# A four-layer graph network on two streams per core: another form of mask, row maximum and normalisation in the first attention layer

**Trace summary.** How to read it: one execution, slowest core, us unless ns; L and a number is a source line. 1 busy time by engine, 2 the same in 40 slices (tenths; PEclk the granted TensorE clock), 3 DMA queues, 4 the chain that set the end, 5 groups by cost and what they waited for, 6 DMA issues and landing times.

```text
span 507.4 us, 7979 instructions; the slowest of 8 cores (494.6 to 507.4 us)
## 1 busy us (share of the span) xinstructions
PE 413.4 (81%) x2830; PEld 252.3 (50%) x2830; DVE 382.2 (75%) x982; ACT 265.3 (52%) x470; POOL 192.6 (38%) x169
## 2 busy tenths in 40 slices
PE   7677897488884768977988888898898989878775
PEld 6224332133333655644755665574575644556464
DVE  3869569986779988289389289469659368689877
ACT  2345475273655354537736925934944554444672
POOL 3323117711403335575455544646647510001110
PEclk9779899598997589999999999999999999999889
DMA  7768989740102000000000000000000000000002
GB/s 216 239 154 242 191 164 237 138 145 1 32 1 63 0 3 0 1 0 1 1 1 2 0 1 2 1 1 1 1 2 0 1 1 0 2 0 1 3 0 84
DMA packets 22263, 24.52 MB, mean 48 GB/s; under 512 B 6224, under 2 KB 17744, under 8 KB 21968
## 3 DMA queue, kind: packets, MB, share of 16 engines
q1 hardware_dynamic: 17744, 20.60, 13.9%
q0 software_dynamic: 4480, 3.41, 5.1%
HBM read 24.27 MB, written 3.15 MB: 54 GB/s over the span
## 4 chain that ended last, share of the span: by engine, by line
DVE 36%; PE 35%; ACT 13%; issue 10%; DMA 2%; POOL 1%; SPq 1%; ACTq 0%; DVEq 0%
PE Y L788 5%; ACT arena L1183 3%; PE U L380 3%; PE G L380 3%; PE G L382 3%; PE U L382 3%; PE U L381 3%; PE G L381 3%; PE U L767 2%; DVE arena L1486 2%; DMA x<-in_x 2%; ACT probs L1153 2%; DVE hT_lo L1278 2%; PE U L770 2%; ACT probs L1142 2%
## 5 line engine op out<-in xcount | busy, mean ns | idle before, releaser
L693 POOL TENSOR_TENSOR arena<-arena 128x512 f16<-128x512 f32 x48 | 60.0, 1253 | 61.6 <-ACT arena L1183 61.6
L1183 ACT ACTIVATE arena<-U,b_col 128x512 f32<-128x512 f32 x96 | 60.7, 685 | 42.7 <-PE Y L382 26.2
L380 PE MATMUL U<-hT_hi,weights_hi 128*128 128x512 f16 x128 | 50.3, 393 | 26.8 <-DVE hT_lo L1278 10.1
L368 POOL TENSOR_TENSOR rstd<-ve,minus_half 128x4 f32<-128x4 f32 x20 | 22.2, 1109 | 112.9 <-DVE mean_neg L498 112.9
L1094 ACT ACTIVATE arena<-U 128x512 f32<-128x512 f32 x64 | 35.6, 597 | 35.9 <-PE U L770 35.9
L1421 DVE TENSOR_TENSOR arena<-P,arena 128x512 f16<-128x512 f32 x40 | 27.4, 685 | 34.9 <-ACT arena L1163 34.8
L380 PE MATMUL Y<-weights_hi,arena 128*128 128x256 f16 x192 | 52.3, 272 | 1.4 <-POOL arena L693 0.7
L382 PE MATMUL Y<-weights_hi,arena 128*128 128x256 f16 x192 | 52.3, 273 | 0.0
L381 PE MATMUL Y<-weights_lo,arena 128*128 128x256 f16 x192 | 52.3, 272 | 0.0
L382 PE MATMUL U<-hT_hi,weights_lo 128*128 128x512 f16 x128 | 50.3, 393 | 0.0
L381 PE MATMUL U<-hT_lo,weights_hi 128*128 128x512 f16 x128 | 50.3, 393 | 0.0
(11 more groups left out here) (201 smaller groups left out, 1054.7 us busy)
## 6 DMA issues: line engine op xcount, KB each, us to landing
arena<-qk_parts SPq DMA_DIRECT2D x24, 128.0 KB, 2.9
weights_hi<-in_L_gnn_W POOLq DMA_DIRECT2D x6, 512.0 KB, 7.9
mask_self<-in_L_gnn_W SPq DMA_DIRECT2D x3, 1024.0 KB, 6.7
arena<-in_L_gnn_W SPq DMA_DIRECT2D x3, 1024.0 KB, 7.7
qk_parts<-arena SPq DMA_DIRECT2D x8, 256.0 KB, 6.2
x<-in_x SPq DMA_DIRECT2D x2, 512.0 KB, 7.3
z<-in_adj SPq DMA_DIRECT2D x1, 1024.0 KB, 10.0
probs<-in_adj SPq DMA_DIRECT2D x1, 1024.0 KB, 13.1
```

The source lines that it names most:

```text
L380: nc.tensor.matmul(dst, ah, bh, start=start, stop=False, skip_group_check=True)
L693: nc.gpsimd.tensor_tensor(GL[:, n % 2, :], GF[:, n % 2, :], GH[:, n % 2, :], ALU.subtract)\
L1183: nc.scalar.activation(dst[:, c % 2, :], U[c % 2][:, :], ACT.Gelu, bias=b1_col[:, l, c:c + 1]).then_inc(g_ready[s], 1)
```

**Starting point.**

| what | value |
|---|---|
| time, median of 3 runs | 506.19 us (504.25 to 506.93) |
| profiled execution, slowest core | span 507.4 us |
| the 8 cores in it | 494.6 to 507.4 us |
| PE busy | 413.4 us, 81% |
| DVE busy | 382.2 us, 75% |
| ACT busy | 265.3 us, 52% |
| POOL busy | 192.6 us, 38% |
| chain that ended last | DVE 36%, PE 35%, ACT 13%, issue 10% |
| 32-bit 128x128 transposes of the tails (L897) | 160, busy 26.8 us |
| DMA | 24.52 MB, nearly all in the first 115 us |

**Task.**

```
h = relu(layernorm(x)); x = x + L0(h, adj)      # then L1 (three graph layers with feed-forward), L2, L3

def L0(x, adj):
    q, k, v = heads(x @ Wq), heads(x @ Wk), heads(x @ Wv)      # 8 heads, 32 wide
    scores = where(adj, q @ k^T / sqrt(32), -inf)
    out = softmax(scores, axis=-1) @ v
    return relu(out) @ Wo
```

**Change tried.** The mask of each stream is turned once on TensorE and copied by ScalarE (`MASK_T`); each column tile gets it by one bf16 matmul of the identity with 512 columns. The row maxima of a group are turned by one transpose, scaled down by 2^15, and sent by a DMA as a 97th row under the query stack, against a row of 2^15 under the key stack. Row tiles are ordered so that the four heads of a row block, in four row groups of TensorE and four banks, are issued together, and they run 24 steps ahead instead of 16. The sums are turned to 128 queries by 16 (four row blocks, four heads), inverted, copied out 32 wide, and turned back. Stream 1's norm and projections, the mask of stream 1, the turned tail weight, the weight loads and splits, and the weave (`ORDER`) get other places.

```diff
-ROW_LEAD = TILES
+ROW_LEAD = TILES + 8
+K_STACK = 3 * DK
+TOP_UNIT = 2.0 ** 15
 LAST_TILE = GROUPS * TILES
 FIRST_WOVEN = LAST_TILE - TILES - 4
 LAST_STEP = LAST_TILE + 12
-QK_0_AT = (-15, -13)
-V_0_AT = (-1, 1)
-TURN_L2W_AT = -7
-TURN_1_AT = -13
-QK_1_AT = (-10, -8, -6, -4)
-V_1_AT = 3
-WARM_UP = 20
-MASKS_1_AT = -2
+VALUES_AFTER = HG + 1
+TAKE_AFTER = TILES + 4
+TOP_AFTER = -6
+QK_0_AT = (-22, -20)
+V_0_AT = (-14, -12)
+TURN_L2W_AT = 30
+STAT_1_AT = -8
+NORM_1_AT = -6
+TURN_1_AT = -3
+QK_1_AT = (1, 2, 3, 4)
+V_1_AT = 14
+WARM_UP = 16
+WARM_TURN = 7
+MASKS_0_T_AT = -16
+MASKS_1_AT = 5
+MASKS_1_T_AT = 18
...
+        MASK_T = [PR[:, i, :, :].rearrange("p t n -> p (t n)").bitcast(BF16).rearrange("p (h j n) -> p h j n", h=2, j=NT)
+                  [:, 0, :, :] for i in (0, 2)]
...
-        GUARD = [[m.rearrange("p t n -> p (t n)").bitcast(BF16).rearrange("p (h t n) -> p h t n", h=2, t=NT)[:, i, :, :]
-                  for m in pair for i in range(2)]
-                 for pair in ((Z[:, :, :], PR[:, 0, :, :]), (PR[:, 1, :, :], PR[:, 2, :, :]))]
...
-        SPLIT_START = [(-11, 2), (8, 4), (16, 4), (22, 4), (28, 4), (34, 4), (41, 4)]
+        SPLIT_START = [(2, 2), (5, 4), (15, 4), (20, 4), (26, 4), (32, 4), (39, 4)]
...
-            q, t = 2 * (i // (2 * NT)) + i % 2, (i % (2 * NT)) // 2
-            return k, s, HG * g + q, q, t, 2 * (t % 2) + i % 2
+            t, q = divmod(i, HG)
+            return k, s, HG * g + q, q, t, q
...
-        def evacuated_at(i):
-            return (i - TILES - 4) // TILES if i >= TILES + 4 and (i - 4) % TILES == 0 else None
-        def guard_parts(eng, a):
-            k, s, h, q, t, _ = row_tile(a)
-            if k >= 2 and a % TILES < 2:
-                eng.wait_ge(sT_ps, (k - 1) * TILES)
-            eng.wait_ge(row_max, a + 1)
-            return GUARD[k % 2][q][:, t, :], mask[s][:, t, :, :].rearrange("p j q -> p (j q)"), NMIN[:, s, h, t:t + 1]
+        def group_at(i, after):
+            k, c = divmod(i - after, TILES)
+            return k if c == 0 and 0 <= k < GROUPS else None
...
                 def bring(s, m):
 
-                    for w, (stack, parts) in enumerate(((QS, (0, 0, 1)), (KS, (0, 1, 0)))):
-                        for i, e in enumerate(parts):
-                            sp.dma_start(stack[DK * i:DK * i + DK, HG * m:HG * m + HG, :],
+                    for w, (stack, hi, pair) in enumerate(((QS, 0, DK), (KS, 2 * DK, 0))):
+                        sp.dma_start(stack[hi:hi + DK, HG * m:HG * m + HG, :],
+                                     bounce[s, m, w, :, 0, :].rearrange("(g r) n -> r g n", g=HG))\
+                          .then_inc(stack_in[m][s], 16)
+                        for e in range(2):
+                            sp.dma_start(stack[pair + DK * e:pair + DK * e + DK, HG * m:HG * m + HG, :],
                                          bounce[s, m, w, :, e, :].rearrange("(g r) n -> r g n", g=HG))\
                               .then_inc(stack_in[m][s], 16)
+                def bring_top(k):
+                    sp.wait_ge(top_ready, k + 2)
+                    g = HG * (k % 2)
+                    sp.dma_start(QS[K_STACK:K_STACK + 1, g:g + HG, :], TOPS[:, k % 2, :]).then_inc(top_in, 16)
...
-                load_adj(1)
-                for w, W in enumerate((L2W, L2attn, L3W)):
-                    load_weight(W_TAIL, w, W, loaded["tail"] if w else loaded["l2w"])
                 for m in range(2):
                     bounce_out(sp, 0, m)
                     sp.wait_ge(bounced[0], 16 * 2 * (m + 1))
                     bring(0, m)
+                load_adj(1)
+                bring_top(0)
+                sp.wait_ge(mask_ready[0], 1)
+                for w, W in enumerate((L2W, L2attn, L3W)):
+                    load_weight(W_TAIL, w, W, loaded["tail"] if w else loaded["l2w"])
                 load_weight(W_UP, 0, W1[0], loaded["up"])
-                for m in range(2):
-                    bounce_out(sp, 1, m)
-                sp.wait_ge(bounced[1], 16 * 4)
...
-                    def row_pair(a):
-                        for a in (a, a + 1):
+                    def rows(a, n):
+                        for a in range(a, a + n):
...
-                        if j == 0:
-                            for done in (guard_dve, guard_act):
-                                pe.wait_ge(done, (TILES * k + 2 * NT * (q // 2 + 1)) // 2)
+                            pe.wait_ge(top_in, 16 * (k + 1))
+                            pe.wait_ge(maskT_ready, 2 * (s + 1))
                         bank = U[b % 2]
                         free.wait(f"U{b % 2}")
-                        nc.tensor.matmul(bank[:, :], KS[0:3 * DK, h, j * P:j * P + P], QS[0:3 * DK, h, :],
+                        nc.tensor.matmul(bank[:, :], KS[0:K_STACK + 1, h, j * P:j * P + P], QS[0:K_STACK + 1, h, :],
                                          start=True, stop=False, skip_group_check=True)
-                        for t in range(NT):
-                            last = nc.tensor.matmul(bank[:, t * P:t * P + P], GUARD[k % 2][q][:, t, j * P:j * P + P],
-                                                    ident_bf[:, :], start=False, stop=(t == NT - 1),
-                                                    skip_group_check=True)
-                        last.then_inc(sT_ps, 1)
+                        nc.tensor.matmul(bank[:, :], ident_bf[:, :], MASK_T[s][:, j, :], start=False, stop=True,
+                                         skip_group_check=True).then_inc(sT_ps, 1)
                         free.by(f"U{b % 2}", (exp_done, b + 1))
 
-                    def weigh(n, what):
+                    def turn_mask(s):
+                        pe.wait_ge(mask_ready[s], 1)
+                        banks, name = mask_banks(s)
+                        for i in range(2):
+                            free.wait(f"{name}{i}")
+                            for j in range(2):
+                                for t in range(NT):
+                                    last = nc.tensor.transpose(
+                                        banks[i][:, :].bitcast(BF16)[:, j * N + t * P:j * N + t * P + P],
+                                        mask[s][:, t, 2 * i + j, :], ident_bf[:, :])
+                            last.then_inc(maskT_ps, 1)
+                            free.by(f"{name}{i}", (maskT_ready, 2 * s + i + 1))
+                    def turn_top(k):
+                        s, g = divmod(k, 2)
+                        pe.wait_ge(row_max, TILES * (k + 1))
+                        free.wait("P1")
+                        nc.tensor.transpose(PB[1][0:TILES, 0:P],
+                                            NMIN[:, s, HG * g:HG * g + HG, :].rearrange("p h t -> p (h t)"),
+                                            ident[:, :]).then_inc(top_ps, 1)
+                        free.by("P1", (top_ready, k + 2))
+                    def turn_sums(k):
+                        pe.wait_ge(taken, 2 * k + 1)
+                        banks, name = sum_banks(k)
+                        free.wait(f"{name}0")
+                        for c in range(NT):
+                            last = nc.tensor.transpose(banks[0][:, c * P:c * P + P], SUMS[:, c * P:c * P + P], ident[:, :])
+                        last.then_inc(inv_ps, 1)
+                        free.by(f"{name}0", (sum_inv, 3 * k + 1))
+                    def spread_inverse(k):
+                        pe.wait_ge(sum_inv, 3 * k + 2)
+                        banks, name = sum_banks(k)
+                        free.wait(f"{name}1")
+                        for c in range(NT):
+                            last = nc.tensor.transpose(banks[1][:, c * P:c * P + P], SUMS[:, c * P:c * P + P], ident[:, :])
+                        last.then_inc(inv_ps, 1)
+                        free.by(f"{name}1", (sum_inv, 3 * k + 3))
+                    def weigh(n):
 
                         k, j = divmod(n, NT)
                         s, g = divmod(k, 2)
-                        bank, name = (YB[0], "Y0") if what == "values" else (YB[1], "Y1")
                         if j == 0:
-                            free.wait(name)
                             pe.wait_ge(v_ready[s], 2)
                         pe.wait_ge(exp_done, HG * (n + 1))
-                        for q in range(HG):
-                            h = HG * g + q
-                            w = V[s][:, j, DK * h:DK * h + DK] if what == "values" else ones[:, 0:DK]
-                            last = nc.tensor.matmul(bank[DK * q:DK * q + DK, :], w, PT[:, (HG * n + q) % (2 * HG), :],
-                                                    start=(j == 0), stop=(j == NT - 1))
-                        if what == "sums":
-                            last.then_inc(pv_done, 1)
+                        for bank, name in ((YB[0], "Y0"), (YB[1], "Y1")):
+                            if j == 0:
+                                free.wait(name)
+                            for q in range(HG):
+                                h = HG * g + q
```

(152 more changed lines are left out.)

24 lines of the change are left out of this document (10 added, 14 removed).

**Forecast.** The first layer's score stage was taken as bound alternately by VectorE and TensorE. Idle time back 10, TensorE's added work 4, later first score 3, guessed shorter waits 9: 10 - 4 - 3 + 9 = 12 us, giving 494 us, between 485 and 504.

**After the run.** Slower: a run takes 0.87% more time than it did.

The changed kernel took 510.5 us (median of the four runs in which neither die ran at a lower clock; over all six it is 512.15) against 506.94 us before: 1.0087 times the time before, 95% interval 1.005 to 1.0123. The forecast was 494 us.

The account below looks back on a forecast made before the run.

Parts of the forecast that it names:

- Both streams' later layers shift with it: Behind the first layer's score stage: both streams' later layers move earlier by the same net 12 us.
- Of the 12.1 us that TensorE idles between 70 and 110 us, 10 come back: First layer's score stage: without mask copies and waits for row maxima, TensorE regains 10 us of idle time.
- a guess of 9: Score stage: shorter waits at group starts and evacuations elsewhere in its 103.5 us give another 9 us.
- the 4 that were forecast: Score stage: TensorE's own work grows by about 4 us, savings set against transposes, mask turning and stream 1's projections.
- the 6 us of the joined mask matmul: Score stage, TensorE: one 512-column mask matmul per tile instead of four of 128 saves some 6 us over all.
- 3 us once, at the start: Before the first score tile: the row of maxima takes about 3 us to travel by DMA.
- The copies were priced at 30.2 us of VectorE: Score stage: removing copies of the mask less the row maximum frees 30.2 us of VectorE.
- The 512-column mask matmul saves perhaps a quarter, 6 us: Score stage, TensorE: joining four mask matmuls cuts their 19.1 us busy time perhaps by a quarter, some 6 us.
- the projections of stream 1, 6 us: Score stage, TensorE: stream 1's query and key projections, some 6 us, move from ahead of the first tile to behind it.
- The 3 us expected here: First score tile: later by 3 us; 5.4 us for more leading maxima, less 5.5 for copies, plus 3 for DMA.
- The rival, that late split weights hold up the second copy of the mask and the stage's end: Score stage's end: weights queue behind the maxima's DMA, the second mask copy stalls, 511 us; slower had chance 0.09.

**Why the prediction was wrong.**

The forecast was 494 us, 12 us less; measured was 0.87% more, about 4 us. On the mean of the 8 cores the last of the 64 score tiles came 1.6 us later instead of 12 us earlier, and what follows it took 2.9 us more instead of the same. So most of the distance from the forecast, 13.6 of 16.5 us, lies in the score stage, which gained nothing. But that alone would have left the time where it was. The main cause of the measured outcome, slower and not equal, is another part of the change: the new order in which the two streams and the end of the first layer are woven, with the new places of the first layer's outputs (stream 0's two steps later, stream 1's two steps earlier). With the order and both outputs put back, and all of the new first layer kept, the kernel took 0.9956 times the time before, 505.0 us; with the new order (and the one wait it needs) alone in the old kernel it took 1.0112 times, 5.7 us more. Taking 0.9956 from 1.0087, the new order and places cost about 6.6 us. They do not simply add up: with the old order and only stream 1's output in its new place the changed kernel took 1.0052 times, so that place costs 4.9 us with the old order, and what the order costs beside it (1.0087 against 1.0052) is within the noise.

- **"Both streams' later layers shift with it" failed, and with it the sign.** The prediction took what follows the stage as fixed, although the diff rewrote the order string. From the last score tile to the end it took 361.2 us before, 364.1 after, and 359.5 with the old order and outputs. In 60 us of the later layers TensorE idled 13.3 us on a core after the change and 7.7 before it; with the new order alone in the old kernel it idled 14.5, with the old order in the changed one 8.7. It is waiting, not work: behind the last tile TensorE is busy 299.5 us on a core before and 298.8 on one after.
- **"Of the 12.1 us that TensorE idles between 70 and 110 us, 10 come back" failed.** 2.5 came back: it is idle 9.6 us there after, on the slowest core. The 8.9 us that it waited for row maxima are gone, but 6.2 us of waiting for the row of maxima sent by DMA took their place. Over the whole stage, first tile to last, the prediction counted on 19 us of idle time (these 10 and a guess of 9), and TensorE was idle only 15.0 us on the mean of the cores; after the change it was idle 14.3. Its own work grew from 81.0 to 85.0 us, the 4 that were forecast, partly by luck, as one part of that sum (the 6 us of the joined mask matmul, below) did not come.
- **Where the stage won and lost.** Its third quarter took 23.4 us instead of 30.9, mostly since the stretched copies are gone (next point): the same quarter of the old first layer, in the run with the new order alone, took 25.2 us on the two cores where nothing was stretched, so by an estimate 5.7 of the 7.5 us are theirs. The first quarter took 7.2 us more: 3.7 of TensorE's work, with stream 1's projections now in it, and 3.5 of idle time, nearly all before the second quarter's first tile, which waited 1.8 to 6.2 us (3.2 on the mean) for the row of maxima. On the slowest core the row was issued 7 us after it was written, because the queue was busy with constants and stream 1's parts, and took another 6.5 us to land; the prediction had allowed 3 us once, at the start. First instruction to last tile: 139.6 us before, 141.2 after, 139.3 with the old order and outputs.
- **The copies were priced at 30.2 us of VectorE, which was mostly waiting.** Their mean of 686 and 1717 ns hid a median of 350: 11.2 us of work and 19 of being held up beside GpSimd's weight splits. Taking them away did not take GpSimd's splits away, and on three of the 8 cores of the changed kernel another copy was held up instead (2.6 to 4.1 us; the second quarter took 29.0 to 29.8 us on these cores and 24.1 to 26.3 on the others). When the maxima were sent earlier it was six cores, with up to 7.0 us.
- **"The 512-column mask matmul saves perhaps a quarter, 6 us" failed.** It takes 0.23 us for four and 0.22 for one; putting the four back into the changed kernel gave 1.0072 against 1.0087, no difference beyond the noise. TensorE's period of four tiles in a clean stretch stayed at 4.6 us, start of one weighing to start of the next: 61.46 to 66.07 us before, 92.58 to 97.14 after. The row scores did halve (0.32 us less per four tiles), but values and sums are now weighed in one block of 1.9 us, and TensorE then meets tiles whose bank ScalarE has not yet emptied: over the stage its score matmuls waited for exponentials 1.1 us in 4 waits, before never, and the weight loads ahead of them 5.9 us in 11, before 5.0 in 6. That the block is the reason was not tested.
- **"Shorter waits elsewhere give, as a guess, another 9" had no row behind it**, and gave nothing: the last quarter grew from 16.2 to 18.6 us. Part of that is the turning of the sums: with the old reciprocals it is 17.6. Part is the order: with the new order alone the old kernel's last quarter took 17.5.
- **The first tile was not later but 1.7 us earlier** (41.9 against 43.6 us), though 24 maxima lead instead of 16. The prediction charged the projections of stream 1, 6 us, behind the first tile and gave nothing back for their leaving the time ahead of it; with its norm and mask moved too, that is the likely reason. The 3 us expected here were not lost.
- **The rival, that late split weights hold up the second copy of the mask and the stage's end, named 511 us, close to the measured time, but not its cause.** No wait of the mask copies for split weights appears among VectorE's waits between 100 and 200 us on the slowest core.

So of the new first layer itself, with the old order and outputs, 2.2 us remain as a gain (0.44%, interval 0.14 to 0.73%), of the 12 forecast: 0.3 us up to the last tile and 1.7 us behind it, by the means over the cores.

**What to carry to other kernels.**

Where a change moves an instruction order that has been tuned to the length of each step, price the order by itself: run the old order with the new code and the new order with the old code before believing either. Before calling an engine's busy time removable, look at the median beside the mean, since a few instructions stretched by another engine are waits and reappear elsewhere. And a wait that stands alone in the trace need not be worth its length: sending the maxima early removed one of 1.8 to 6.2 us on every core and gained nothing. And before adding up the idle time that a change gives back, add up how much idle time the stage has.

**What the runs showed of the hardware that was not expected.**

- A cast of 128x512 that takes 0.43 us took 6.94 us, and a tensor_scalar of 0.35 us took 7.65 us, while GpSimd ran its subtractions of 1.15 us back to back. They ended when GpSimd paused (the second) or behind a transfer that it issued (the first), not between two of its subtractions.
- Issuing a transfer can be slow by itself: on the slowest core of the changed kernel SyncE took 1.7 to 4.4 us for each of seven small constants between 44.8 and 62.6 us, and everything behind them in program order waited. The transfer engines were over 90% busy up to 56 us, but 2% between 60 and 62 us, where one issue took 2.3 us, so their load alone does not explain it.
- A row of 4 KB took 3.4 to 9.2 us from issue to landing on the 8 cores of the changed kernel, and 5.5 to 7.3 us when ScalarE's queue sent it.
- Four bf16 matmuls of 128 columns with a new stationary operand for each took no longer than one of 512 (0.23 against 0.22 us), so the weight loads between them were fully hidden.
